# First attention: PSUM rings of two entries of two banks for maxima, and of two and one bank for scores

**Profiler page.** One profiled execution on the slowest core, in us unless ns is written; L12 is line 12 of the kernel. 1 busy time (PEld: TensorE's weight loads), 2 busy tenths in 40 slices (PEclk: granted clock), 3 DMA queues, 4 the chain that ended last, 5 costly groups with the idle time before them and its releaser, 6 DMA issues. The chain is left out here.

```text
span 1148.0 us, 15375 instructions
## 1 busy us (share of the span) xinstructions
PE 1050.4 (91%) x5466; PEld 700.0 (61%) x5466; DVE 806.7 (70%) x1244; ACT 602.2 (52%) x829; POOL 213.6 (19%) x166
## 2 busy tenths in 40 slices
PE   4889898989999998599999899999999987999997
PEld 4443333333334333377887678888888766888886
DVE  7588888888888883555666776473746766677765
ACT  1427767777677677242222255353534345566664
POOL 4200101011010100224445100000000522444430
PEclk7888999999999999879999999999999999999999
DMA  4000000000000000204233010000000103645442
GB/s 140 1 1 1 1 1 1 1 1 1 1 1 1 1 1 1 98 17 165 98 127 101 5 38 20 0 18 0 0 0 1 46 28 74 173 139 137 139 123 68
DMA packets 27656, 50.73 MB, mean 44 GB/s; under 512 B 7216, under 2 KB 14128, under 8 KB 27600
## 3 DMA queue, kind: packets, MB, share of 16 engines
q1 hardware_dynamic: 27600, 49.99, 14.7%
HBM read 48.61 MB, written 1.38 MB: 44 GB/s over the span
## 5 line engine op out<-in xcount | busy, mean ns | idle before, releaser
L868 DVE TENSOR_REDUCE ac_mxp<-ps 128x2 f32<-128x1024 f32 (+1 forms) x337 | 310.9, 963 | 56.0 <-PE ps L677 56.0
L843 ACT ACTIVATE ac_p<-ps 128x1024 f32<-128x1024 f32 x256 | 248.2, 1024 | 74.1 <-PE ps L688 70.7
L677 PE MATMUL ps<-a_kk,ac_qa 64*128 64x512 f32 x512 | 163.1, 474 | 36.3 <-DVE ac_mxp L868 31.4
L677 PEld LDWEIGHTS ps<-a_kk,ac_qa 64*128 64x128 f32 x512 | 68.3, 187 | 150.7 <-DVE ac_mxp L868 120.7
L688 PE MATMUL ps<-ac_qb,a_kk 64*128 64x512 f32 x512 | 136.0, 435 | 2.8 <-ACT a_krep L795 1.3
L702 PE MATMUL ps<-ac_p,a_vall 128*32 128x512 f32 x1024 | 137.0, 608 | 0.0
L1425 DVE TENSOR_TENSOR e_hl<-e_hf,e_hh 128x512 fp32r<-128x512 f32 x96 | 101.5, 1095 | 47.5 <-ACT e_hh L1579 46.8
L929 POOL CAST a_kk<-a_krep 32x1024 fp32r<-32x1024 f32 x32 | 33.1, 1036 | 322.9 <-ACT ac_p L843 292.5
L1679 DVE TENSOR_TENSOR e_hf<-e_t,e_cwb 128x512 f32<-128x512 f32 x96 | 84.3, 905 | 7.6 <-issue 7.2
L688 PEld LDWEIGHTS ps<-ac_qb,a_kk 64*128 64x128 f32 x512 | 62.5, 187 | 24.7 <-ACT ac_p L843 10.6
L1563 ACT ACTIVATE a_out<-ps 128x512 f32<-128x512 f32 x68 | 40.7, 599 | 63.9 <-PE ps L381 62.8
(11 more groups left out here) (248 smaller groups left out, 2089.9 us busy)
## 6 DMA issues: line engine op xcount, KB each, us to landing
e_cwb<-e_cwd SPq DMA_DIRECT2D x64, 256.0 KB, 3.8
e_raw<-in_experts SPq DMA_DIRECT2D x34, 256.0 KB, 2.7
e_cwb<-e_cwd SPq DMA_DIRECT2D x16, 512.0 KB
e_raw<-in_experts SPq DMA_DIRECT2D x17, 384.0 KB, 3.1
mo_w<-in_wmod SPq DMA_DIRECT2D x2, 1536.0 KB, 7.7
x_tok<-in_x SPq DMA_DIRECT2D x2, 512.0 KB, 4.6
out_x<-a_out SPq DMA_DIRECT2D x4, 256.0 KB, 2.3
a_out<-in_rep_k SPq DMA_DIRECT2D x1, 512.0 KB, 8.7
```

The source lines that it names most:

```text
L677: last = nc.tensor.matmul(ps[:, bank + i, :], qa[rows, u % 2, j * P:(j + 1) * P], kk[g % 2][rows, h, half * HALF:(half + 1) * HALF], start ...
L843: nc.scalar.activation(probs[:, step % SLOTS, pair::2, :], ps[:, bank:bank + 2, :], ACT.Exp, scale=SCALE).then_inc(score_free, 1)
L868: nc.vector.tensor_reduce(flat[:, p:p + size], ps[:, bank:bank + size, :], AX.X, ALU.max)\
```

**Old kernel.**

| what | us |
|---|---|
| median of 3 runs | 1150.31 |
| lowest, highest | 1147.85, 1151.66 |
| the profiled execution: time, span | 1149.81, 1148.0 |
| TensorE busy | 1050.4 (91%) |
| VectorE busy | 806.7 (70%) |
| ScalarE busy | 602.2 (52%) |
| L868, reductions of maxima, all 337 | 310.9 |
| L843, exponentials, all 256 | 248.2 |

**Reference program.**

```python
h = _layernorm(x, axis=-1) * (1 + ca) + sa
x = x + ga * _L0_attn_ref(h, ...)

def _L0_attn_ref(X, Wq, Wk, Wv, Wo):
    q = (X @ Wq).reshape(B, S, 32, 8).transpose(0, 2, 1, 3)
    k = (X @ Wk).reshape(B, S, 8, 8).transpose(0, 2, 1, 3)
    v = (X @ Wv).reshape(B, S, 8, 8).transpose(0, 2, 1, 3)
    k = jnp.repeat(k, 4, axis=1)
    v = jnp.repeat(v, 4, axis=1)
    scores = jnp.einsum('bhqd,bhkd->bhqk', q, k) / np.sqrt(8)
    weights = jax.nn.softmax(scores, axis=-1)
    out = jnp.einsum('bhqk,bhkd->bhqd', weights, v)
    return out.transpose(0, 2, 1, 3).reshape(B, S, 256) @ Wo
```

**Patch.** The ring of the maxima becomes two entries of two banks (3 to 6), so that each step has two entries. The ring of the scores becomes an entry of two banks (0, 1) and one of one bank (2). A score entry takes the next one or two blocks of the unit wherever they fall, so that it can run across the pairs of heads and across key steps; it ends where the ring of 16 blocks in `probs` wraps. Products of two banks (keys, values) go to the entry of two banks. The small work of the lead is put at other places among its 21 entries of maxima, and some banks of the parts that follow are renumbered.

```diff
-    SCORE_BANKS, MAX_BANKS, MAX_SIZE, PVB = (0, 2), (4, 6), (2, 1), 7
+    RING, PLACE = SLOTS * GQ, (0, 2, 1, 3)
+    SCORE_BANKS, SCORE_SIZE, MAX_BANKS, MAX_SIZE, PVB = (0, 2), (2, 1), (3, 5), (2, 2), 7
...
-        AT_Q, AT_V, AT_V_TURNED = 0, 2, 6
-        AT_KEYS, AT_JOB = {4: 1, 12: 2, 18: 3}, {8: 4, 10: 5, 14: 6, 16: 7, 20: 8, 22: 9}
+        AT_Q, AT_V, AT_V_TURNED = 0, 2, 5
+        AT_KEYS, AT_JOB = {3: 1, 9: 2, 14: 3}, {6: 4, 8: 5, 10: 6, 12: 7, 15: 8, 17: 9}
...
+        def s_next(size):
+            older = 0 if s_last[0] <= s_last[1] else 1
+            return older if size <= SCORE_SIZE[older] else 0
...
+        def s_scores(u, until):
+            taken = []
+            while s_scores.done < until:
+                b = s_scores.done
+                size = min(SCORE_SIZE[s_next(1)], RING - b % RING)
+                s_take((u, b), size)
+                taken.append((u, b, size))
+                s_scores.done += size
+            return taken
...
-                for pair in range(2):
-                    s_take((u, kt, pair))
+                score_steps[u, kt] = s_scores(u, (kt + 1) * GQ)
...
+                for tile in ((1, 0) if before == 0 else (0, 1)):
+                    rows = tile_rows(tile)
+                    last = nc.tensor.matmul(ps[:, bank + tile, :], qa[rows, u % 2, j * P:(j + 1) * P],
+                                            kk[g % 2][rows, head_of(pair, tile), half * HALF:(half + 1) * HALF],
+                                            start=True, stop=True)
...
-                for tile in (first, 1 - first):
+                for i in (range(size) if b % 2 != before else reversed(range(size))):
+                    kt, pair, tile = (b + i) // GQ, (b + i) // 2 % 2, (b + i) % 2
...
+                    before = None
+                    for x, entry in itertools.zip_longest(step_blocks[u, kt], score_steps[u, kt]):
+                        if x is not None:
+                            before = max_blocks(x, before)
+                        if entry is not None:
+                            before = scores(entry, before)
...
-                    if step >= SLOTS:
-                        act.wait_ge(pv_mm, step - SLOTS + 1)
-                    for pair in range(2):
+                    for _, b, size in score_steps[u, kt]:
+                        newest = u * STEPS + (b + size - 1) // GQ
+                        if newest >= SLOTS:
+                            act.wait_ge(pv_mm, newest - SLOTS + 1)
...
-                        nc.scalar.activation(probs[:, step % SLOTS, pair::2, :], ps[:, bank:bank + 2, :], ACT.Exp,
+                        nc.scalar.activation(probs[:, place:place + size, :], ps[:, bank:bank + size, :], ACT.Exp,
```

More of the change, by code:

```diff
@@ L4 @@
 from contextlib import ExitStack
+import itertools
 import numpy as np
@@ L492, in attention0_heads @@
         qb = chip.sb("ac_qb", [P, 2, HALF], F32R, ctx)
-        probs = chip.sb("ac_p", [P, SLOTS, GQ, HALF], ctx=ctx)
+        probs = chip.sb("ac_p", [P, RING, HALF], ctx=ctx)
         ot = chip.sb("ac_ot", [P, 2, HALF], ctx=ctx)
@@ L500, in attention0_heads @@
             chip.sem("ac_" + s) for s in ("sful", "sfre", "mful", "mfre", "mrdy", "pv", "out", "zero", "job", "ord"))
-        vT = probs[0:KV_HEADS * DH, SLOTS - 1, 0:2, :]
+        vT = probs[0:KV_HEADS * DH, RING - GQ:RING - GQ + NH, :]
         m4q = m4[:].rearrange("p u q (h r) -> p u q h r", h=GQ)
@@ L521, in attention0_heads, with s_take @@
         s_job = [0, 0]
[L523 to L527, removed]
+        def s_next(size):
+            older = 0 if s_last[0] <= s_last[1] else 1
+            return older if size <= SCORE_SIZE[older] else 0
+        def s_take(key, size=1):
+            n, slot = len(s_place), s_next(size)
+            s_place[key] = n, slot, s_last[slot], s_job[slot]
+            s_last[slot] = n + 1
+            s_job[slot] = key[1] + 1 if key[0] == "job" else 0
+        def s_scores(u, until):
[7 more added lines that the diff above has]
+            return taken
         for k in range(2 * NH):
             s_take(("job", k))
-        s_take(("rep", 0))
+        s_take(("rep", 0), NH)
         s_take(("qa", 0))
@@ L536, in attention0_heads @@
             if i == AT_V:
-                s_take(("v", 0))
+                s_take(("v", 0), NH)
             if i == AT_V_TURNED:
@@ L540, in attention0_heads @@
             if i in AT_KEYS:
-                s_take(("rep", AT_KEYS[i]))
+                s_take(("rep", AT_KEYS[i]), NH)
             if i in AT_JOB:
@@ L544, in attention0_heads @@
         s_take(("qb", 0))
+        score_steps = {}
         for u in range(UNITS):
+            s_scores.done = 0
             for kt in range(STEPS):
                 if kt == REP_STEP and u % NH == 0 and KREPS <= u // NH + 3 < KV_HEADS:
-                    s_take(("rep", u // NH + 3))
+                    s_take(("rep", u // NH + 3), NH)
                 if kt == QA_STEP and u + 2 < UNITS:
@@ L589, in exps_done @@
         def exps_done(u, kt):
-            return s_place[u, kt, 1][0] + 1
+            _, b, _ = [entry for step in range(kt + 1) for entry in score_steps[u, step] if entry[1] < (kt + 1) * GQ][-1]
+            return s_place[u, b][0] + 1
         @block.tensor
@@ L663, in spread_q_max, with max_blocks @@
                 last.then_inc(score_full, 1)
-            def max_blocks(x):
+            def max_blocks(x, before):
                 bank = m_bank(x)
[L668 to L678, removed]
-                last.then_inc(max_full, 1)
@@ L681, in scores @@
-            def scores(u, kt, pair, first):
-                bank = s_bank((u, kt, pair))
-                if kt == 0 and pair == 0:
+                u, p = divmod(x, BLOCKS)
+                g, qh = group_of(u)
+                j, pair, half = p // BLOCKS_Q, p // (2 * NH) % 2, p // 2 % NH
+                if p == 0:
+                    pe.wait_ge(score_free, s_place["qa", u][0] + 1)
+                if qh == 0 and j == 0 and half == 0:
+                    pe.wait_ge(att.kk_done, g * GQ + 2 * pair + 2)
@@ new lines, in max_blocks, with scores @@
+                for tile in ((1, 0) if before == 0 else (0, 1)):
[3 more added lines that the diff above has]
+                                            start=True, stop=True)
+                last.then_inc(max_full, 1)
+                return tile
+            def scores(entry, before):
+                u, b, size = entry
+                bank = s_bank((u, b))
+                if b == 0:
@@ L685, in scores @@
                     pe.wait_ge(score_free, s_place["qb", u][0] + 1)
-                for tile in (first, 1 - first):
+                for i in (range(size) if b % 2 != before else reversed(range(size))):
+                    kt, pair, tile = (b + i) // GQ, (b + i) // 2 % 2, (b + i) % 2
                     rows = tile_rows(tile)
-                    last = nc.tensor.matmul(ps[:, bank + tile, :],
+                    last = nc.tensor.matmul(ps[:, bank + i, :],
                                             kk[group_of(u)[0] % 2][rows, head_of(pair, tile), kt * P:(kt + 1) * P],
@@ L702, in values @@
                     last = nc.tensor.matmul(ps[h * QUAD:(h + 1) * QUAD, PVB, :], vall[:, group_of(u)[0], kt, :],
-                                            probs[:, step % SLOTS, h, :], start=(kt == 0), stop=(kt == STEPS - 1),
+                                            probs[:, (step % SLOTS) * GQ + PLACE[h], :], start=(kt == 0), stop=(kt == STEPS - 1),
                                             skip_group_check=True)
@@ L720, in _ @@
             for i, x in enumerate(lead_blocks):
-                max_blocks(x)
+                max_blocks(x, None)
                 if i == AT_Q:
@@ L836, in _ @@
                         keep_q(qb, "qb", u + 1)
-                    if step >= SLOTS:
-                        act.wait_ge(pv_mm, step - SLOTS + 1)
-                    for pair in range(2):
-                        n, slot, _, _ = s_place[u, kt, pair]
-                        bank = SCORE_BANKS[slot]
+                    for _, b, size in score_steps[u, kt]:
+                        newest = u * STEPS + (b + size - 1) // GQ
+                        if newest >= SLOTS:
+                            act.wait_ge(pv_mm, newest - SLOTS + 1)
+                        n, slot, _, _ = s_place[u, b]
+                        bank, place = SCORE_BANKS[slot], (u * BLOCKS + b) % RING
                         act.wait_ge(score_full, n + 1)
-                        nc.scalar.activation(probs[:, step % SLOTS, pair::2, :], ps[:, bank:bank + 2, :], ACT.Exp,
+                        nc.scalar.activation(probs[:, place:place + size, :], ps[:, bank:bank + size, :], ACT.Exp,
                                              scale=SCALE).then_inc(score_free, 1)
@@ L2280, in two_adaln_layers_kernel @@
                     first_norm(nc, chip, parts, att, mod)
-                parts = [NormPart(nc, chip, tiles[0], 0, 3, 4, 0, (5, 6), (7, 4)),
```

(3 more changed lines are left out.)

**Forecast.** VectorE was taken to bound each key step, 2.80 us where it was 3.00 us; 0.20 us over 128 steps is 25 us, less a few for ScalarE's waits, plus a little from the lead, giving 1128 us, range 1106 to 1151 us.

**Outcome.** Run time went up by 1.8%.

| | before | after |
|---|---|---|
| median, us | 1149.13 (4 runs) | 1170.47 (4 runs) |
| ratio to before | | 1.0185, 95% interval 1.0171 to 1.0198 |
| span of the profiled execution, us | 1148.0 | 1167.6 |
| first product with the values starts at, us | 91.25 | 87.67 |
| the half's output is turned (eight transposes) at, us | 451.72 | 470.56 |

The account below looks back on a forecast made before the run.

Parts of the forecast that it names:

- faster by 0.20 us a step: Loop of key steps: a step takes 2.80 us where it took 3.00 us, 25 us over 128 steps.
- four blocks of maxima would cost VectorE 2.44 us: VectorE's maxima in a key step: two reductions of 1219 ns, 2.44 us, where four blocks took 2.54 us.
- TensorE's waits for VectorE would shrink: Maxima ring in the key steps: each refill has 1.22 us of cover; TensorE's sequencer had waited 91.4 us for reductions.
- VectorE bounds a step: Key steps: VectorE with small work stands at 2.59 us, above ScalarE's 2.44 us and TensorE's some 2.45 us plus unit work.
- its idle time per entry stays at 0.15 us or falls: VectorE's maxima entries: idle unchanged at 0.15 us makes a step 2.90 us, idle vanished 2.60 us; 2.80 us taken.
- ScalarE's time, 2.44 us in a step: Key steps: ScalarE's exponentials take 2.18 us and its other copies about 0.26 us, 2.44 us together.
- "a few" us for its new waits: Key steps: new waits of ScalarE take a few us off the 25 us gain.
- TensorE was put at 2.45 us a step: TensorE in a key step: eight products together give some 2.45 us, plus its unit work.
- The case against: Score ring: each of ScalarE's 2.75 entries a step waits 0.24 us for TensorE; step 3.10 us, whole 1163 us; slower 0.14.
- ScalarE's fixed cost grows by 0.13 us a step: Exponentials in the key steps: five doubles and six singles make 2.18 us a step where it was 2.05 us.
- the lead gains a little: Lead before the key steps: 28 reductions become 21, which adds a little to the gain.

**Why the prediction was wrong.**

The forecast was 1128 us, faster by 0.20 us a step; the kernel took 1170.47 us, slower by some 0.15 us a step and by more where no maxima are left. The main cause is the new score ring together with TensorE's order. With a ring of two banks and one, TensorE fills three entries in 90 of 128 steps, and the third needs the banks of the first, whose exponential takes 1.02 us (0.60 us where that entry has one bank). TensorE waits for it at the head of its queue with the values and the next maxima behind. With the new score ring beside the old maxima ring the kernel took 1203.89 us, 54 us above the old one; the new maxima ring beside it gave 33 us of them back. Between 100 and 400 us the old kernel's weight loads for the scores waited 1.6 us for ScalarE, the changed one's 55.9 us. Issuing the values ahead of that third entry, and changing nothing else, gave 1149.19 us, the time of the old kernel; the same move for the third entry of maxima in the old kernel gave 1145.29 us, so that with both third entries moved the new rings are still 3.9 us slower. Halving the exponentials took the changed kernel to 1140.47 us, 30.0 us lower, and the old kernel to 1146.82 us, 2.7 us lower.

Point by point:

- That four blocks of maxima would cost VectorE 2.44 us where they cost 2.54 us held for the durations: 1218 ns each, two to a step. Durations that follow each other overlap a little (four of these took 4.61 us), so they add up to more than the engine is at work: VectorE, small work included, was at work 2.54 us a step before (253.9 us in 100 steps) and 2.47 us after (234.2 us in 95 steps), and not 2.59 us as forecast. The Trainium skill, "VectorE: DVE Perf Modes", section on the TRN2 errata, gives VectorE 120 cycles of fixed cost on a PSUM source at 0.96 GHz; by that an estimate for 1024 columns is 1192 ns and for 512 it is 658 ns. The traces have 1218 and 685 ns, 26 to 27 ns more, and the sums here go by the traces.
- That TensorE's waits for VectorE would shrink, as each refill has 1.22 us of cover, held (91.4 to 43.5 us in 300 us), and beside the new score ring the new maxima ring was worth 33 us.
- That VectorE bounds a step, and that its idle time per entry stays at 0.15 us or falls, was the step that failed. The idle time went to 0.29 us (55.0 us over 191 entries), and a step of 3.16 us held 2.47 us of VectorE's work. VectorE's reductions are fed by a queue that also holds the scores, and a wait for ScalarE there starves VectorE. The prediction counted ScalarE's time, 2.44 us in a step (2.31 us by the trace, 219.1 us in 95 steps), and took an engine below the bound for harmless, with "a few" us for its new waits. The count says nothing on how soon it frees the one entry that the queue's head needs.
- TensorE was put at 2.45 us a step. Steps in which nothing waits took 2.12 us after and 2.11 us before, so this was too high; nothing in the forecast hung on it.
- The case against, in which the new score ring makes the kernel slower, named the right ring but the wrong direction: it had ScalarE wait 0.24 us an entry for TensorE, 1163 us in all. ScalarE did wait 59.4 / 257 = 0.23 us an entry, but it had waited 52.4 / 200 = 0.26 us before. What was new was TensorE waiting for ScalarE. That 1163 us came near the 1170.47 us measured was luck.
- That ScalarE's fixed cost grows by 0.13 us a step held in size (0.12 us). It doesn't make the loss by itself: the changed kernel with the values moved carries it too.
- That the lead gains a little held: 3.6 us (the first product with the values starts at 87.67 us and not at 91.25 us). With the old maxima ring and its places in the lead put back it starts at 91.54 us.

Not settled: the 54 us of the score ring are not split to the end. The place of the third entry explains 21 us in the changed kernel. Whether the rest comes of three banks in place of four or of the uneven sizes wasn't tried. Four banks for each of the two rings and one for the values would be nine, and there are eight.

The Trainium skill, "TensorE: Matmul & The Clock Gate", section "The mechanism" of its part on row and column tiling, says that matrix products start and end strictly in program order. The trace agrees: the values at 203.97 us, whose operands had been ready for over a step, start only behind the score entry that waited until 203.54 us.

**What to carry to other kernels.**

Where several rings are fed from one in-order queue, a bank moved from one ring to another can move the wait, and the wait then costs whatever stands behind it. Follow each engine's refill to the instruction at the head of the shared queue, and ask how long the entry that it needs has been in the drainer's hands: here a third entry of scores, placed three products after the first, met an exponential of 1.02 us, though ScalarE was idle over a quarter of the time. Put work that is ready, such as the values of two steps before, between an entry and its reuse; it was worth 21 us here in the changed kernel and 5 us in the old one.

**What the runs showed that was not expected.**

- Two exponentials in a row overlap by some 0.1 us: 1.02 and 0.60 us took 1.51 us, and splitting an exponential costs less than the two mean durations say. With one exponential of two banks made as two of one bank in three of four steps, ScalarE's busy time rose by 0.04 us a step where 0.13 us was expected.
- Halving the exponentials in the kernel before left the steps that hold no small work as they were: 3.25, 2.11 and 2.70 us in both. What it gained stands in the last eleven steps, where no maxima are left: they took 26.0 us where they took 28.9 us. There ScalarE's time counts in the old kernel too (the granted clock was 1.00 there in both).
- With both rings of two banks and one (new score ring, old maxima ring) a step took 3.41 us, more than with the old pair of rings (3.02 us) or with the new pair (3.16 us).
